# Moving the loads of x from the chunk boundary to the middle of a chunk, with one beta buffer fewer

## The chip, the cores and the metric

The kernel runs on the 8 cores of one Trainium2 chip; each core takes one sequence of the batch. The metric is the device time in microseconds (us) of the slowest core. A core has TensorE (PE, matmuls), VectorE (DVE), ScalarE (ACT), GpSimd (POOL) and SyncE (SP). Each works through its own instructions in order. SP and ACT also issue DMAs from their own instruction streams; a DMA that waits for a semaphore holds up what stands behind it on the same engine.

## The reference

One layer with two branches on a layer norm of x, where x is (8, 4096, 1024) in float32:

```python
xn = layernorm(x)
# branch 1 (H = 1536)
gate = xn @ Wg.T
u    = xn @ Wi.T
y    = causal_depthwise_conv4(u) + conv_b
ig   = sigmoid(y @ lru_Wi.T + bi); rg = sigmoid(y @ lru_Wg.T + bg)
alpha = exp(-8 * softplus(lam) * rg)
beta  = sqrt(1 - alpha**2 + 1e-6)
h[t]  = alpha[t] * h[t-1] + beta[t] * ig[t] * y[t]      # scan over time
a = (gelu(gate) * h) @ Wo.T
# branch 2: xr, xk = token shifts of xn with mu_r, mu_k
f = sigmoid(xr @ W_r.T) * (square(relu(xk @ W_k.T)) @ W_v.T)
out = x + a + f
```

## The kernel before, in words

A core holds x transposed, 1024 rows (8 tiles of 128 partitions) by 4096 time steps, and takes the time in 8 chunks of T = 512 columns (`NCH = 8`). All activations of a chunk stay in SBUF. Weights come through a ring of nine slots. In chunk 0 they are loaded as float32, cast on DVE (line 269) and written back to memory as bfloat16 by POOL (line 273); later chunks load that copy (line 280), one weight block per group of matmuls (line 290). SP issues all weight loads, as soon as the slot's last reader is done.

The instructions are planned in Python in program order. `P.op` puts each on its engine's list and works out which semaphores it has to wait for: a reader waits for the last writer of a buffer, a writer for its readers. `t_x`, `t_beta` and so on are these trackers. So the order of the calls is the order on each engine. A DMA load of x tile j for chunk c+1 goes into `x_sb`, which holds two chunks; it waits until chunk c-1's output tile j, stored from the same place, has left.

For each chunk c the order is:

- **B** (`plan_B`): 12 groups for u (PE, then a copy from PSUM to `u_bf` on ACT, line 415, over PSUM banks 2, 3, 0, 1 in turn), the convolution on DVE (lines 421 to 430) into `y_bf`, 8 groups for W_r with tanh on ACT, 12 groups for the gate with gelu on ACT.
- **C1, first half** (`plan_c1`, j = 0 to 5): two groups of 12 matmuls for each j and a tanh each, into `ti_hf` and `trg_hf`.
- **E1 woven with C2** (`plan_e1`, 8 units; `plan_c2`, 6 units). E1: 8 matmuls with W_k, relu (line 512) and square (line 515) on ACT. C2, for tile j: on ACT alpha = Exp (line 476), then into beta Square (line 479), Ln (line 482) and Exp (line 485); on DVE (ti + 1) * beta (line 489), which is the one reader of beta; a product on POOL (line 493; on DVE in chunk 0); the scan on DVE (line 497); another product (line 504). `alpha2`, `beta2` and `igs2` have three buffers each, chosen by `rot3` (j modulo 3).
- **`mid()`**, for chunks 0 to 6: the statistics and normalization of chunk c+1. `plan_casts` makes from each x tile a bf16 copy on DVE (line 334) and a bf16 square on ACT (line 337), three buffers each. `plan_A` sums both over the partitions with one-row matmuls on PE (lines 349 and 353, 16 matmuls), works out mean and rstd in one-row instructions on ACT and DVE (lines 356 to 370), spreads them with matmuls (lines 373 and 376) and normalizes and shifts on DVE and POOL (lines 384 to 405).
- **C1, second half** (j = 6 to 11), then **E2 woven with C2** (`plan_e2`: matmuls with W_v, two DVE instructions, lines 524 and 528).
- **D** (`plan_D`): 8 groups with Wo, an addition into x on DVE (line 562), and the store of the output tile, issued on ACT (line 567).

The eight loads of x for chunk c+1 (line 581) are issued on ACT at the top of the loop over chunks, ahead of `plan_B(c)`, so right behind the output stores of chunk c-1. x of chunk 0 is loaded by SP before the loop.

Of the kernel before, what the change touches and what calls it, by code (L numbers as in the profile page):

```python
# [5 lines left out]
F32 = mybir.dt.float32  # L6
# [103 lines left out]
def build_program(S, T):  # L110
    NCH = S // T
# [20 lines left out]
    def sb(name, shape, dt):  # L132
        return stack.enter_context(nc.sbuf_tensor(name, shape, dt))
# [11 lines left out]
    ka_bf = sb("ka_bf", [128, ND * T], BF16)  # L145
    alpha2 = sb("alpha2", [128, 3 * T], F32)
    xbh2 = sb("xbh2", [128, 2 * T], F32)
    beta2 = sb("beta2", [128, 3 * T], F32)
    igs2 = sb("igs2", [128, 3 * T], F32)
    scr2 = sb("scr2", [128, 2 * T], F32)  # L150
    diff2 = sb("diff2", [128, 2 * T], F32)
# [24 lines left out]
    P = Prog()  # L176
# [8 lines left out]
    t_ti = [Tr() for _ in range(NH)]  # L185
# [4 lines left out]
    t_ka = [Tr() for _ in range(ND)]  # L190
    t_alpha = [Tr() for _ in range(3)]
    t_xbh = [Tr() for _ in range(2)]
    t_beta = [Tr() for _ in range(3)]
    t_igs = [Tr() for _ in range(3)]
    t_s2 = [Tr() for _ in range(2)]
    t_diff = [Tr() for _ in range(2)]
# [15 lines left out]
    def xv(cc, j):  # L212
        b = ((cc % 2) * ND + j) * T
        return x_sb[:, b:b + T]
# [9 lines left out]
    def tile(t_buf, j):  # L224
        return t_buf[:, j * T:(j + 1) * T]

    def rot(buf, i):
        return buf[:, (i % 2) * T:((i % 2) + 1) * T]
# [4 lines left out]
    def rot3(buf, i):  # L233
        return buf[:, (i % 3) * T:((i % 3) + 1) * T]
# [49 lines left out]
    def mm_group(ps_i, slot, K, rhs_views, rhs_trs, extra_reads=()):  # L284
        nk = K // 128
        rsv = ring_view(slot, K)
        for kh in range(nk):
# [10 lines left out]
         reads=[], writes=[t_cv], sem="cd0", inc=16)  # L298
    for j in range(ND):
        P.op("sync",  # L300
             lambda e, o=xv(0, j), ap=x_d.ap()[j * 128:(j + 1) * 128, 0:T]:
             e.dma_start(o, ap),
             reads=[], writes=[t_x[0][j]], sem=f"xd{j}", inc=16)
    P.op("vector", lambda e: e.memset(ones_bf[:], 1.0), writes=[t_ones])
    P.op("vector", lambda e: e.memset(ones_r[:], 1.0), writes=[t_onesr])
    t_cb = Tr()
# [8 lines left out]
         reads=[t_cv], writes=[t_sh])  # L315
    P.op("scalar", lambda e: e.activation(s_half[:], s_half[:], AF.Ln, bias=1.0),
         reads=[], writes=[t_sh])
    P.op("scalar", lambda e: e.activation(s_half[:], s_half[:], AF.Copy, scale=-4.0),
         reads=[], writes=[t_sh])
    P.op("scalar", lambda e: e.activation(bi_h[:], cv_sb[:, 72:84], AF.Copy, scale=0.5),  # L320
         reads=[t_cv], writes=[t_bih])
    P.op("scalar", lambda e: e.activation(bg_h[:], cv_sb[:, 84:96], AF.Copy, scale=0.5),
         reads=[t_cv], writes=[t_bgh])
# [8 lines left out]
    def plan_casts(cc, j):  # L332
        P.op("vector", lambda e, o=rot3(xbf4, j), i=xv(cc, j):
             e.tensor_copy(o, i),
             reads=[t_x[cc % 2][j]], writes=[t_xbf[j % 3]])
        P.op("scalar", lambda e, o=rot3(sq4, j), i=xv(cc, j):
             e.activation(o, i, AF.Square),
             reads=[t_x[cc % 2][j]], writes=[t_sq[j % 3]])
# [115 lines left out]
    def plan_CE(c, mid=None):  # L454
        def plan_c1(j):
            P.scope = f"C1_{c}_{j}"
            pi = (4, 6, 2)[j % 3]
            pr = (5, 7, 3)[j % 3]
            s = fetch_weight("lwi", j, c)
            mm_group(pi, s, H, y_views, t_y)  # L460
            P.op("scalar", lambda e, o=tile(ti_hf, j), p=psum[pi],
                 b=bi_h[:, j:j + 1]:
                 e.activation(o, p[:, :], AF.Tanh, bias=b, scale=0.5),  # L463
                 reads=[t_ps[pi], t_bih], writes=[t_ti[j]])
            s = fetch_weight("lwg", j, c)
            mm_group(pr, s, H, y_views, t_y)
            P.op("scalar", lambda e, o=tile(trg_hf, j), p=psum[pr],
                 b=bg_h[:, j:j + 1]:
                 e.activation(o, p[:, :], AF.Tanh, bias=b, scale=0.5),  # L469
                 reads=[t_ps[pr], t_bgh], writes=[t_trg[j]])  # L470

        def plan_c2(j):
            P.scope = f"C2_{c}_{j}"
            sh = s_half[:, j:j + 1]
            P.op("scalar", lambda e, o=rot3(alpha2, j), i=tile(trg_hf, j),
                 sh=sh: e.activation(o, i, AF.Exp, bias=sh, scale=sh),  # L476
                 reads=[t_trg[j], t_sh], writes=[t_alpha[j % 3]])
            P.op("scalar", lambda e, o=rot3(beta2, j), i=rot3(alpha2, j):
                 e.activation(o, i, AF.Square),  # L479
                 reads=[t_alpha[j % 3]], writes=[t_beta[j % 3]])  # L480
            P.op("scalar", lambda e, o=rot3(beta2, j), i=rot3(beta2, j):
                 e.activation(o, i, AF.Ln, bias=cb[:, 0:1], scale=-1.0),  # L482
                 reads=[t_cb], writes=[t_beta[j % 3]])
            P.op("scalar", lambda e, o=rot3(beta2, j), i=rot3(beta2, j):
                 e.activation(o, i, AF.Exp, bias=cb[:, 2:3], scale=0.5),  # L485
                 reads=[t_cb], writes=[t_beta[j % 3]])
            P.op("vector", lambda e, o=rot3(igs2, j), i=tile(ti_hf, j),
                 b=rot3(beta2, j):
                 e.scalar_tensor_tensor(o, i, 1.0, b, ALU.add, ALU.mult),  # L489
                 reads=[t_ti[j], t_beta[j % 3]], writes=[t_igs[j % 3]])  # L490
            pe_ = "vector" if c == 0 else "gpsimd"
            P.op(pe_, lambda e, o=rot(xbh2, j), i=rot3(igs2, j),
                 y=tile(y_bf, j): e.tensor_mul(o, i, y),  # L493
                 reads=[t_igs[j % 3], t_y[j]], writes=[t_xbh[j % 2]])
            P.op("vector", lambda e, o=rot3(igs2, j), a=rot3(alpha2, j),
                 b=rot(xbh2, j), i=hc[:, j:j + 1]:
                 e.tensor_tensor_scan(o, a, b, i, ALU.mult, ALU.add),  # L497
                 reads=[t_alpha[j % 3], t_xbh[j % 2], t_hc],
                 writes=[t_igs[j % 3]])
            P.op(pe_, lambda e, o=hc[:, j:j + 1],  # L500
                 i=rot3(igs2, j)[:, T - 1:T]: e.tensor_copy(o, i),
                 reads=[t_igs[j % 3]], writes=[t_hc])
            P.op(pe_, lambda e, o=tile(gg_bf, j), h=rot3(igs2, j):
                 e.tensor_mul(o, o, h),  # L504
                 reads=[t_igs[j % 3]], writes=[t_gg[j]])

        def plan_e1(j):
            P.scope = f"E1_{c}_{j}"
            s = fetch_weight("wk", j, c)
            mm_group(0 + j % 2, s, D, xk_views, t_xk)  # L510
            P.op("scalar", lambda e, o=rot(scr2, j), p=psum[0 + j % 2]:
                 e.activation(o, p[:, :], AF.Relu),  # L512
                 reads=[t_ps[0 + j % 2]], writes=[t_s2[j % 2]])
            P.op("scalar", lambda e, o=tile(ka_bf, j), i=rot(scr2, j):
                 e.activation(o, i, AF.Square, scale=0.7071067811865476),
                 reads=[t_s2[j % 2]], writes=[t_ka[j]])

        def plan_e2(j):
            P.scope = f"E2_{c}_{j}"
            s = fetch_weight("wv", j, c)  # L520
            mm_group(2 + j % 2, s, D, ka_views, t_ka)
            P.op("vector", lambda e, o=rot(scr2, j), i=tile(tf_hf, j),
                 p=psum[2 + j % 2]:
                 e.scalar_tensor_tensor(o, i, 1.0, p[:, :], ALU.add,  # L524
                                        ALU.mult),
                 reads=[t_tf[j], t_ps[2 + j % 2]], writes=[t_s2[j % 2]])
            P.op("vector", lambda e, o=xv(c, j), i=rot(scr2, j):
                 e.tensor_add(o, o, i),
                 reads=[t_s2[j % 2]], writes=[t_x[c % 2][j]])

        def weave(aa, bb):
            out = []
            na, nb = len(aa), len(bb)
            i = k = 0
            while i < na or k < nb:
                if i < na:
                    out.append(aa[i]); i += 1
                if k < nb:
                    out.append(bb[k]); k += 1
            return out  # L540

        for j in range(6):
            plan_c1(j)
        for unit in weave([(plan_e1, j) for j in range(ND)],
                          [(plan_c2, j) for j in range(6)]):
            unit[0](unit[1])
        if mid is not None:
            mid()
        for j in range(6, NH):
            plan_c1(j)  # L550
        for unit in weave([(plan_e2, j) for j in range(ND)],
                          [(plan_c2, j) for j in range(6, NH)]):
            unit[0](unit[1])
# [18 lines left out]
    plan_A(0)  # L572

    for c in range(NCH):
        if c + 1 < NCH:
            for j in range(ND):
                P.op("scalar",
                     lambda e, o=xv(c + 1, j),
                     ap=x_d.ap()[j * 128:(j + 1) * 128,
                                 (c + 1) * T:(c + 2) * T]:  # L580
                     e.dma_start(o, ap),
                     reads=[], writes=[t_x[(c + 1) % 2][j]],
                     sem=f"xd{j}", inc=16)
        plan_B(c)

        def mid():
            for j in range(3):
                plan_casts(c + 1, j)
            plan_A(c + 1)
        plan_CE(c, mid if c + 1 < NCH else None)  # L590
        plan_D(c)
# [61 lines left out]
```

How the kernel before makes its waits and increments, by code:

```python
                def body(e):  # L98
                    for waits, fn, s, inc in entries:
                        for ws, wv in waits:
                            e.wait_ge(sems[ws], wv)
                        if fn is not None:
                            ins = fn(e)
                            ins.then_inc(sems[s], inc)
```

## Time and profile before

| | us |
|---|---|
| median of 2 runs | 2038.14 |
| the two runs | 2031.48 and 2044.80 |
| the profiled execution, own time | 2045.75 |
| its span on the slowest core (core 0) | 2044.2 |
| fastest core's span (core 5) | 2014.5 |
| granted clock of PE, mean on core 0 | 0.866 of full |
| PE busy, core 0 | 1555.6 |
| DVE busy | 928.5 |
| ACT busy | 732.2 |

How to read it: the span runs from the first to the last instruction of one core. Busy time leaves out DMA issues and waits. An idle time of an engine is put down to what released it. The landing time of a DMA runs from its issue to the moment at which its semaphore is raised. In the timelines `ACTq` and `SPq` are DMA issues by those engines, and the figures in square brackets are the idle time ahead of an instruction and its releaser. A matmul's start is measured; its end is modelled.

### The profile page before, as it was taken

Reading aid. Unit: us, or ns where it says so; the run is one execution under the profiler, and the core shown is the slowest. Engines: PE = TensorE matmul, PEld = TensorE weight load, DVE = VectorE, ACT = ScalarE, POOL = GpSimd, SP = SyncE. Lnnn points to the kernel's source line nnn. Section 1 sums busy time; section 2 is a strip of 40 time slices with the busy share of each in tenths; the row PEclk is TensorE's granted clock in tenths of the full one; section 3 lists DMA queues with packets and bytes.
Section 4 is the critical chain, followed back from the end, with each engine's and each line's share of the span. In section 5 each row is a group of like instructions: output and inputs, shape, how many; then the busy total and the mean of one; then the engine's idle time right before and its main releaser. Section 6 shows DMA issues by size and latency. Waiting matters only on the chain.

```text
span 2044.2 us, 22671 instructions; the slowest of 8 cores (2014.5 to 2044.2 us)
## 1 busy us (share of the span) xinstructions
PE 1555.6 (76%) x6304; PEld 636.7 (31%) x6304; DVE 928.5 (45%) x1256; ACT 732.2 (36%) x1110; POOL 343.1 (17%) x524
## 2 busy tenths in 40 slices
PE   1447343547987799679968798779968997979886
PEld 0112111213432244233423343224423342324332
DVE  7542336444316551465426561655146542656015
ACT  2112331401245422751364234542275136423452
POOL 0121001000013200321021201320032102120122
PEclk7879666859877899888999899789978998889998
DMA  4559432648532365235533364236523653335442
GB/s 114 185 183 306 144 93 83 225 123 284 149 104 67 98 211 155 75 114 183 170 106 90 120 210 134 68 98 211 155 70 112 190 169 106 87 120 166 138 118 76
DMA packets 117259, 286.78 MB, mean 140 GB/s; under 512 B 13712, under 2 KB 13712, under 8 KB 117136
## 3 DMA queue, kind: packets, MB, share of 16 engines
q1 hardware_dynamic: 93456, 228.69, 38.4%
q10 hardware_dynamic: 17280, 31.46, 4.3%
q0 software_dynamic: 6400, 25.17, 3.0%
q8 instruction: 55, 0.90, 0.2%
q14 instruction: 68, 0.56, 0.1%
HBM read 243.33 MB, written 41.94 MB: 140 GB/s over the span
## 4 chain that ended last, share of the span: by engine, by line
PE 57%; DVE 12%; issue 11%; ACT 9%; DMA 6%; POOL 4%; ACTq 1%; DVEq 0%; POOLq 0%; SPq 0%
PE pb L290 54%; POOL xbh L493 3%; DVE igs L497 2%; DVE igs L489 2%; DVE ring L269 2%; DMA ring<-lwg 1%; ACT alpha L476 1%; DVE scr L524 1%; ACT beta L482 1%; PE pb L349 1%; ACT beta L479 1%; DMA wg_s<-ring 1%; PE pb L353 1%; DMA wi_s<-ring 1%; ACT scr L512 1%
## 5 line engine op out<-in xcount | busy, mean ns | idle before, releaser
L290 PE MATMUL pb<-y_bf,ring 128*128 128x512 bf16 x2304 | 522.8, 390 | 46.3 <-DVE ring L269 46.2
L290 PE MATMUL pb<-xn_bf,ring 128*128 128x512 bf16 x1536 | 351.7, 388 | 48.0 <-DVE ring L269 44.7
L290 PEld LDWEIGHTS pb<-y_bf,ring 128*128 128x128 bf16 x2304 | 228.4, 100 | 345.5 <-issue 105.8
L489 DVE SCALAR_TENSOR_TENSOR igs<-ti_hf,beta 128x512 f32<-128x512 f16 x96 | 73.6, 767 | 457.8 <-ACT beta L485 457.7
L290 PE MATMUL pb<-ka_bf,ring 128*128 128x512 bf16 x512 | 168.2, 493 | 136.2 <-DVE scr L524 95.6
L290 PE MATMUL pb<-xk_bf,ring 128*128 128x512 bf16 x512 | 157.2, 468 | 125.1 <-ACT scr L512 68.6
L290 PEld LDWEIGHTS pb<-xn_bf,ring 128*128 128x128 bf16 x1536 | 151.0, 99 | 247.2 <-issue 91.4
L415 ACT ACTIVATE u_bf<-pb 128x512 bf16<-128x512 f32 x96 | 55.5, 600 | 437.7 <-PE pb L290 435.1
L497 DVE TENSOR_TENSOR_SCAN igs<-alpha,hc,xbh 128x512 f32<-128x512 f32 x96 | 123.3, 1284 | 146.0 <-POOL xbh L493 144.8
L290 PE MATMUL pb<-gg_bf,ring 128*128 128x512 bf16 x768 | 176.2, 390 | 16.7 <-DVE ring L269 15.3
L493 POOL TENSOR_TENSOR xbh<-igs,y_bf 128x512 f32<-128x512 f32 x84 | 96.9, 1153 | 538.0 <-DVE igs L489 538.0
L426 DVE SCALAR_TENSOR_TENSOR scr<-u_bf,cv_sb,scr 128x512 f32<-128x512 bf16 x192 | 144.2, 751 | 20.5 <-DVE scr L421 0.5
L290 PE MATMUL pb<-xr_bf,ring 128*128 128x512 bf16 x512 | 118.4, 390 | 41.1 <-DVE ring L269 37.7
L469 ACT ACTIVATE trg_hf<-pb,bg_h 128x512 f16<-128x512 f32 x96 | 66.0, 687 | 188.0 <-PE pb L290 188.0
L290 PEld LDWEIGHTS pb<-ka_bf,ring 128*128 128x128 bf16 x512 | 56.5, 116 | 243.6 <-issue 214.0
L463 ACT ACTIVATE ti_hf<-pb,bi_h 128x512 f16<-128x512 f32 x96 | 66.0, 687 | 181.8 <-PE pb L290 181.7
L290 PEld LDWEIGHTS pb<-xk_bf,ring 128*128 128x128 bf16 x512 | 54.5, 112 | 225.3 <-issue 195.4
L269 DVE CAST ring<-ring 128x1024 bf16<-128x1024 f32 (+1 forms) x80 | 63.1, 797 | 121.3 <-PE pb L290 70.0
L290 PEld LDWEIGHTS pb<-gg_bf,ring 128*128 128x128 bf16 x768 | 76.5, 100 | 118.0 <-issue 36.4
L433 POOL COPY u_bf<-u_bf 128x3 bf16<-128x3 bf16 x96 | 34.8, 363 | 421.9 <-DVE y_bf L430 398.1
L447 ACT ACTIVATE gg_bf<-pb 128x512 bf16<-128x512 f32 x96 | 57.3, 597 | 124.9 <-PE pb L290 116.6
L504 POOL TENSOR_TENSOR gg_bf<-gg_bf,igs 128x512 bf16<-128x512 bf16 x84 | 98.9, 1177 | 0.4 <-issue 0.4
(72 smaller groups left out, 1338.0 us busy)
## 6 DMA issues: line engine op xcount, KB each, us to landing
ring<-lwi_s SPq DMA_DIRECT2D x84, 384.0 KB, 3.1
ring<-lwg_s SPq DMA_DIRECT2D x84, 384.0 KB, 3.3
ring<-wi_s SPq DMA_DIRECT2D x84, 256.0 KB, 4.0
ring<-wg_s SPq DMA_DIRECT2D x84, 256.0 KB, 2.7
ring<-wo_s SPq DMA_DIRECT2D x56, 384.0 KB, 3.1
out<-x_sb ACTq DMA_DIRECT2D x64, 256.0 KB, 3.6
x_sb<-x ACTq DMA_DIRECT2D x56, 256.0 KB, 6.9
ring<-wr_s SPq DMA_DIRECT2D x56, 256.0 KB, 3.0
```

The lines of the kernel that those rows point to most:

```text
L269: P.op("vector", lambda e, o=rsv, i=stage: e.tensor_copy(o, i), reads=[t_ring[2 * q], t_ring[2 * q + 1]], writes=[t_ring[s]])
L290: return e.matmul(p[:, :], rsv[:, kh * 128:(kh + 1) * 128], v, start=st, stop=sp)
L415: e.activation(o, p[:, :], AF.Copy),
L426: e.scalar_tensor_tensor(o, i, w, s2, ALU.mult, ALU.add),
L433: e.tensor_copy(o, i),
L447: e.activation(o, p[:, :], AF.Gelu),
L463: e.activation(o, p[:, :], AF.Tanh, bias=b, scale=0.5),
L469: e.activation(o, p[:, :], AF.Tanh, bias=b, scale=0.5),
L489: e.scalar_tensor_tensor(o, i, 1.0, b, ALU.add, ALU.mult),
L493: y=tile(y_bf, j): e.tensor_mul(o, i, y),
L497: e.tensor_tensor_scan(o, a, b, i, ALU.mult, ALU.add),
L504: e.tensor_mul(o, o, h),
```

## The change

There are two edits. The loop that issues the loads of x for chunk c+1 on ACT moves from the top of the chunk loop into `mid()`, ahead of `plan_casts(c + 1, j)`. `mid()` stands between the two halves of C1 and runs for chunks 0 to 6, so the number of loads stays at 56. And `beta2` and `t_beta` get two buffers in place of three, chosen by j modulo 2 (`rot`).

```diff
-    beta2 = sb("beta2", [128, 3 * T], F32)
+    beta2 = sb("beta2", [128, 2 * T], F32)
...
-    t_beta = [Tr() for _ in range(3)]
+    t_beta = [Tr() for _ in range(2)]
...
-            P.op("scalar", lambda e, o=rot3(beta2, j), i=rot3(alpha2, j):
+            P.op("scalar", lambda e, o=rot(beta2, j), i=rot3(alpha2, j):
                  e.activation(o, i, AF.Square),
-                 reads=[t_alpha[j % 3]], writes=[t_beta[j % 3]])
+                 reads=[t_alpha[j % 3]], writes=[t_beta[j % 2]])
...
             P.op("vector", lambda e, o=rot3(igs2, j), i=tile(ti_hf, j),
-                 b=rot3(beta2, j):
+                 b=rot(beta2, j):
                  e.scalar_tensor_tensor(o, i, 1.0, b, ALU.add, ALU.mult),
-                 reads=[t_ti[j], t_beta[j % 3]], writes=[t_igs[j % 3]])
+                 reads=[t_ti[j], t_beta[j % 2]], writes=[t_igs[j % 3]])
...
     for c in range(NCH):
-        if c + 1 < NCH:
+        plan_B(c)
+
+        def mid():
             for j in range(ND):
                 P.op("scalar",
                      lambda e, o=xv(c + 1, j),
...
                      e.dma_start(o, ap),
                      reads=[], writes=[t_x[(c + 1) % 2][j]],
                      sem=f"xd{j}", inc=16)
-        plan_B(c)
-
-        def mid():
             for j in range(3):
                 plan_casts(c + 1, j)
             plan_A(c + 1)
```

## Rows read from the trace of the kernel before

**Rows 1.** The page: busy time of the engines, share of the span, instructions.

```profile
PE 1555.6 (76%) x6304; PEld 636.7 (31%) x6304; DVE 928.5 (45%) x1256; ACT 732.2 (36%) x1110; POOL 343.1 (17%) x524
```

**Rows 2.** Waits of TensorE, core 0: line, releaser, sum in us, times, longest.

```profile
PE pb L349 <- DVE xbf L334: 48.3, 7, 13.0
...
PE pb L290 <- ACT u_bf L415: 3.1, 4, 1.4
```

**Rows 3.** Timeline, boundary before chunk 4: start, duration (us), engine, line, operation, count.

```profile
1173.68 4.58 ACTq L581 DMA_DIRECT2D x_sb<-x  x8
...
1178.41 2.07 ACT L415 ACTIVATE u_bf<-pb 128x512 bf16<-128x512 f32 x4 [38.92 <-PE pb L290]
...
1172.14 21.24 PE L290 MATMUL pb<-xn_bf,ring 128*128 128x512 bf16 x96
```

**Rows 4.** Timeline of the middle of chunk 4: ACT, then TensorE.

```profile
1290.62 0.63 ACT L515 ACTIVATE ka_bf<-scr 128x512 bf16<-128x512 f32 x1
...
1294.35 0.63 PE L353 MATMUL pb<-sq,ones_bf 128*1 128x512 bf16 x1
...
1299.67 0.38 PE L353 MATMUL pb<-sq,ones_bf 128*1 128x512 bf16 x1
```

**Rows 5.** First x burst: timeline; line 581, cores 0, 1, 7 (ns min/median/max; landings us).

```profile
25.56 0.60 ACT L379 ACTIVATE rb_sb<-pb 128x512 f32<-128x512 f32 x1 [2.28 <-PE pb L376]
...
25.58 5.12 ACTq L581 DMA_DIRECT2D x_sb<-x  x8
...
L581 ACTq DMA_DIRECT2D x_sb<-x x8: 386/453/1093, 25.6 to 30.1; - x8
...
DMA to landing us min/median/max: 6.0/6.4/6.9
...
L581 ACTq DMA_DIRECT2D x_sb<-x x8: 334/451/452, 23.4 to 26.9; - x8
...
DMA to landing us min/median/max: 2.7/5.0/5.6
...
L581 ACTq DMA_DIRECT2D x_sb<-x x8: 334/451/452, 25.3 to 28.8; - x8
...
DMA to landing us min/median/max: 2.8/7.9/8.2
```

**Rows 6.** Timeline of SP's queue, middle of chunk 4.

```profile
1289.02 0.32 SPq L280 DMA_DIRECT2D ring<-lwi_s  x1
...
1310.42 0.32 SPq L280 DMA_DIRECT2D ring<-lwg_s  x1
```

**Rows 7.** Timeline of the middle of chunk 0: ACT, then TensorE.

```profile
300.29 0.63 ACT L515 ACTIVATE ka_bf<-scr 128x512 bf16<-128x512 f32 x1
...
301.59 0.38 PE L353 MATMUL pb<-sq,ones_bf 128*1 128x512 bf16 x1 [1.77 <-ACT sq L337]
...
306.38 0.38 PE L353 MATMUL pb<-sq,ones_bf 128*1 128x512 bf16 x1
```

**Rows 8.** Timeline of beta, chunk 4: ACT and DVE in each half.

```profile
1276.17 1.66 DVE L489 SCALAR_TENSOR_TENSOR igs<-ti_hf,beta 128x512 f32<-128x512 f16 x1 [0.32 <-ACT beta L485]
...
1282.33 0.63 ACT L479 ACTIVATE beta<-alpha 128x512 f32<-128x512 f32 x1
...
1353.85 0.63 ACT L479 ACTIVATE beta<-alpha 128x512 f32<-128x512 f32 x1
...
1354.68 0.68 DVE L489 SCALAR_TENSOR_TENSOR igs<-ti_hf,beta 128x512 f32<-128x512 f16 x1
...
1365.35 0.68 DVE L489 SCALAR_TENSOR_TENSOR igs<-ti_hf,beta 128x512 f32<-128x512 f16 x1
```

**Rows 9.** Line 581 on core 0, boundary in front of chunk 5: issues and landings.

```profile
L581 ACTq DMA_DIRECT2D x_sb<-x x8: 399/474/674, 1395.6 to 1399.8; - x8
...
DMA to landing us min/median/max: 4.6/6.9/9.8
```

**Rows 10.** Waits of TensorE on core 3, behind line 415.

```profile
PE pb L290 <- ACT u_bf L415: 10.9, 5, 4.3
```

More of the change, by code:

```diff
@@ L477, in plan_c2 @@
                  reads=[t_trg[j], t_sh], writes=[t_alpha[j % 3]])
-            P.op("scalar", lambda e, o=rot3(beta2, j), i=rot3(alpha2, j):
+            P.op("scalar", lambda e, o=rot(beta2, j), i=rot3(alpha2, j):
                  e.activation(o, i, AF.Square),
-                 reads=[t_alpha[j % 3]], writes=[t_beta[j % 3]])
-            P.op("scalar", lambda e, o=rot3(beta2, j), i=rot3(beta2, j):
+                 reads=[t_alpha[j % 3]], writes=[t_beta[j % 2]])
+            P.op("scalar", lambda e, o=rot(beta2, j), i=rot(beta2, j):
                  e.activation(o, i, AF.Ln, bias=cb[:, 0:1], scale=-1.0),
-                 reads=[t_cb], writes=[t_beta[j % 3]])
-            P.op("scalar", lambda e, o=rot3(beta2, j), i=rot3(beta2, j):
+                 reads=[t_cb], writes=[t_beta[j % 2]])
+            P.op("scalar", lambda e, o=rot(beta2, j), i=rot(beta2, j):
                  e.activation(o, i, AF.Exp, bias=cb[:, 2:3], scale=0.5),
-                 reads=[t_cb], writes=[t_beta[j % 3]])
+                 reads=[t_cb], writes=[t_beta[j % 2]])
             P.op("vector", lambda e, o=rot3(igs2, j), i=tile(ti_hf, j),
-                 b=rot3(beta2, j):
+                 b=rot(beta2, j):
                  e.scalar_tensor_tensor(o, i, 1.0, b, ALU.add, ALU.mult),
-                 reads=[t_ti[j], t_beta[j % 3]], writes=[t_igs[j % 3]])
+                 reads=[t_ti[j], t_beta[j % 2]], writes=[t_igs[j % 3]])
             pe_ = "vector" if c == 0 else "gpsimd"
```

## The prediction, made before the change was run

> **What bounds the kernel now.** The page first: TensorE (PE) is busy 76% of the span [rows 1], so a quarter of the span is PE waiting, and a change counts where it lengthens or shortens such a wait. Next the waits of PE on the slowest core, core 0. The largest sum stands behind the casts at line 269, which only chunk 0 has, the one chunk that casts weights. The two rows that this change can touch are small: 48.3 us in seven waits of the first statistics matmul (line 349), and 3.1 us in four waits behind the copies of u (line 415) [rows 2]. Then the timeline at the two places between which the loads of x move.
>
> The first place is the boundary between two chunks. ACT issues the eight loads there in 4.58 us, and only then copies the first four u tiles, back to back, at 1178.41. PE meanwhile runs 96 matmuls in 21.24 us without a gap [rows 3]: it has four PSUM banks to fill, and the first comes free just in time. So the loads cost ACT some 4.6 us there and PE next to nothing.
>
> The second is the middle of a chunk, at `mid()`. ACT's last activation before it starts at 1290.62. DVE is the later one: the statistics wait for its first cast of x [rows 2], which stands behind the scans in DVE's queue. The first matmul on a square (line 353) starts at 1294.35 and the eighth at 1299.67 [rows 4]. PE stands still before these, and the 144 matmuls of the second half of C1 (12 groups of 12) are queued behind them. This stretch is on the path that sets the end.
>
> **The change, part by part.** Removed from the boundary: eight DMA issues per chunk in front of the u copies, seven times. What it returns is at most the waits of PE behind line 415, 3.1 us in all [rows 2]. ACT's other 4.6 us per boundary only move the convolution on DVE earlier, and PE does not wait for it. At the start of chunk 0 nothing is returned: PE waits there for the casts at line 269. I take -3.1 us; the bounds are 0 and -3.1.
>
> Added in the middle: the same eight issues, now directly in front of the work that reads x. ACT's queue then holds eight issues, three squares that wait for landings, and behind them the other squares, the statistics rows, the copy of the rstd broadcast and the tanh of C1. DVE's queue holds the casts of x, and behind them the normalization, the token shift and the x updates of E2. PE's holds the statistics matmuls and the second half of C1; POOL's holds its half of the normalization. SP's weight loads wait for ring slots that PE frees. All of them move later together, so what the squares lose, PE loses.
>
> How much is that? No load of x is issued in the middle now, so I take the bursts of the same eight loads elsewhere. I count from the moment at which the last activation ahead of the burst starts, because an issue does not wait for the activation ahead of it to end: at the start of the kernel the activation at 25.56 took 0.60 us, and the first issue went out at 25.58 [rows 5]. The burst most like the middle is the one at the start of chunk 0: no wait for output stores, and a nearly idle weight queue. On core 0 its eight loads are issued in 5.12 us from 25.6 on and the landings take 6.0 to 6.9 us; on core 1 the eight are issued from 23.4 to 26.9 and land after 2.7 to 5.6 us; on core 7 from 25.3 to 28.8, after 2.8 to 8.2 us [rows 5]. In the middle of a chunk SP issues one weight load at 1289.02 and the next only at 1310.42 [rows 6], so the queue is quiet there too.
>
> Three things can hold the statistics back. A square takes 0.63 us (line 515's form [rows 4]), with about 0.12 us of hand-over to PE, so 0.75 us.
> - The first landing. Core 0: 6.0 + 0.75 = 6.75 us after the start of the burst, where the matmul now starts 1294.35 - 1290.62 = 3.73 us after it. Late by 3.0.
> - ACT's own issuing. Core 1: the last issue (0.45 us) ends 26.9 + 0.45 - 23.4 = 3.95 after the first, + 0.75 = 4.7, late by 1.0. Core 0: 5.12 + 0.75 = 5.9, late by 2.1.
> - The last landing. The eighth square's matmul now starts 1299.67 - 1290.62 = 9.05 us after, so it is late by (landing of the last - 8.3). Core 0: at most 30.1 + 6.9 - 25.6 = 11.4, so at most 3.1; core 1: 26.9 + 5.6 - 23.4 = 9.1, 0.8; core 7: 28.8 + 8.2 - 25.3 = 11.7, 3.4.
>
> That is 1.0 (core 1), 3.0 (core 0), 3.4 (core 7) per middle; I take 3.0, the slowest core's own burst, and one timeline for chunks 1 to 6. Chunk 0 has its middle too, where DVE is early: the first and eighth matmuls on squares start 1.30 and 6.09 us after the last activation [rows 7]. The same sums give 6.75 - 1.30 = 5.5 on core 0; core 1 gives 9.1 + 0.75 - 6.09 = 3.8, core 7 gives 6.4.
>
> The Trainium skill ("DMA: Bandwidth & Descriptors", section "Anatomy of one DMA — SWDGE (gpsimd) path") puts a DMA at about 2.0 us fixed plus its bytes over 436 GB/s, as an estimate 2.6 us for one such load and 6.8 us for eight. Core 1's first landing agrees with it; core 0's first and the last ones of all three cores do not, and there the measurements decide. By that rule no landing would bind, only the issuing; the second rival below is this case, worked from rows.
>
> The clock does not change this sum. PE is at the lower of its two levels (1.2 GHz) at the first statistics matmuls already: 0.63 us in the row at 1294.35 against 0.38 in the one at 1299.67 [rows 4], so a longer wait ahead of them has no faster clock to lose.
>
> The third buffer of beta is taken away: the Square of tile j must wait until DVE has read beta of tile j-2. In the first half this is always past: the tightest Square starts at 1282.33, and the read of two tiles before ended at 1276.17 + 1.66 = 1277.83. In the second half it bites: a Square at 1353.85 has to wait for the read at 1354.68 + 0.68 = 1355.36, 1.5 us late, and the one after it about as much. But the first is used only at 1365.35, when ACT's three steps (about 2.3 us) have long ended [rows 8]. The time until that read hides it. 0 us.
>
> Sum against the profiled execution (2045.75 us): 6 x 3.0 + 5.5 - 3.1 = +20.4, so 2066.2, a factor 1.010. This execution stands at the upper of the two runs around the median of 2038.14; on the median the sum is **2058.5 us**.
>
> **The rivals.**
> - Little is exposed. The loads land as on core 1, or faster still: 6 x 1.0 + 3.8 - 3.1 = +6.7, 2045. For it: other cores' first landings of 2.7 and 2.8 us. Against it: core 0 and core 7 in the same burst.
> - Only core 0's issuing is exposed, with landings as early as on core 1: 6 x 2.1 + (5.12 + 0.75 - 1.30) - 3.1 = +14, 2052. For it: in chunks 1 to 6 a first landing below 5.1 us and a last one below 10.4 are enough, and two of three cores show the first, one the second.
> - The burst meets traffic. At the boundary in front of chunk 5 the last load landed 1399.8 + 9.8 - 1395.6 = 14.0 us after the first issue [rows 9]: 5.7 us per middle, 8.7 in chunk 0: 6 x 5.7 + 8.7 - 3.1 = +40, 2078. From a last landing at 14.1 us on it is slower by over 2%. Against it: SP's quiet queue. For it: the cores share memory, and the other cores may be loading.
> - Beta bites. If DVE's queue stopped hiding it, 1.5 + 1.6 us in each of 8 chunks come on top: +25, 2083.
> - Not slower. The boundary returns more than the middle costs. Core 3 loses 10.9 us there, 4.3 in one wait [rows 10]. With this gain and core 1's landings: 6 x 1.0 + 3.8 - 10.9 = -1, 2037. It decides where the boundary waits exceed the sum of the seven middles. Against it: core 0, the slowest, shows only 3.1.
>
> **How the numbers follow.** Chances: the forecast (+17 to +30) 0.45; only the issuing 0.2; little exposed 0.12; traffic 0.15, of which 0.09 beyond 2%; beta 0.03; not slower 0.05. The range runs from just below the rival of little exposure to the traffic rival: 2042 to 2078. A measurement of this kernel can tell about 2% from no change. Faster by over 2% 0.01, within 2% 0.87, slower by over 2% 0.12: the forecast is a loss, but one inside that bound.
>
> **What the changed kernel's profile would show.** Right: the squares (line 337) and the casts (line 334) wait for a DMA into x_sb; the first statistics matmul waits some 3 us longer, the eighth matmul on a square starts 12 us after line 515 instead of 9; the first u copy starts straight behind the output stores and the waits behind line 415 are gone; the gap of the Squares at line 479 appears only in the second half, with the same spacing of line 489. Wrong: no DMA wait in the middle, landings above 9 us there, a longer wait of PE behind line 512 (beta in the first half), or fewer than 144 matmuls' worth of C1 moved with the statistics.

## The result

The changed kernel is slower, by less than forecast: the ratio of its time to that of the kernel before is 1.0049, 95% interval 1.0038 to 1.0061. The medians are 2046.06 us (43 runs) and 2035.91 us (42 runs), so about +10 us where +20 was forecast. The time lies inside the stated range; the change is half as large as forecast. In some executions of either kernel all cores of a die ran slower at a lower granted clock; the ratios here and below leave these out, the medians and counts do not.

The spans of the profiled executions moved unevenly. Core 0, the slowest before, became faster; core 7 took its place. First the spans and mean granted clocks of these two cores in the changed kernel, then the waits of TensorE on core 7 (line, releaser, sum in us, times, longest):

```profile
core 0: 2036.9 us, clock 0.879
...
core 7: 2046.2 us, clock 0.872
```

```profile
PE pb L349 <- DVE xbf L334: 61.0, 13, 13.0
...
PE pb L376 <- ACT rows L370: 13.6, 8, 1.7
...
PE pb L349 <- ACT sq L337: 8.1, 1, 8.1
```

The waits in front of the matmuls on the casts (line 349) sum to 61.0 + 8.1 us here; in the kernel before they are 49.5 us on the same core and 48.3 us on core 0 ([rows 2]). They are also more in number, fourteen in place of seven, because later tiles are waited for as well. The waits behind the copies of u (line 415) are gone from the list on every core.

Core 0's place before was chance. In chunk 1 of that execution its gate matmuls ran slower than they do in the changed kernel. This row is the kernel before, from the timeline of TensorE on core 0:

```profile
530.96 25.42 PE L290 MATMUL pb<-xn_bf,ring 128*128 128x512 bf16 x96
```

The same 96 matmuls in the changed kernel, core 0:

```profile
526.58 21.10 PE L290 MATMUL pb<-xn_bf,ring 128*128 128x512 bf16 x96
```

Nothing waits in either stretch; the mean granted clock was 0.81 from 515 to 593 us before, and 1.00 from 515 to 575 us in the changed kernel. Cores 0 and 1 lost 13.6 us each in the W_r, gate and first C1 matmuls of this one chunk; no core did in the profile of the kernel with only the beta edit (below). Of the profiles of the other kernels only that of experiment 4 has such stretches, in chunks 0 and 7 and on the four cores of the same die, so it belongs to an execution and not to a kernel. Without its 13.6 us core 0 would have spanned 2030.6 us, and the slowest core would have been core 3, with 2036.7 us: the core of [rows 10], which waits longest at the boundaries.

So the chunks are better compared as a mean over the cores. In the table C1a and C1b are the two halves of C1, and the stats are the sixteen statistics matmuls (lines 349 and 353). The table is worked out from the starts of the matmuls: a stage runs from its first matmul to the first of the next stage, in us, mean of 8 cores in one profiled execution each. "Beta only" is the first experiment, "best" the fifth.

```
                                beta only   before   changed   best
chunk 0, E1 (up to the stats)        81.7     81.7      88.7    81.6
chunk 0, C1 first half               41.5     42.7      42.4    42.4
chunks 1-6, u groups                134.6    134.4     125.8   125.8
chunks 1-6, W_r, gate, C1a          398.8    402.3     398.8   398.8
chunks 1-6, E1 (up to the stats)    206.8    205.9     215.4   205.8
chunks 1-6, stats to C1b             64.9     66.9      70.3    70.4
chunks 1-6, C1b                     196.1    196.4     197.6   196.0
```

It shows three movements: +7.0 us in chunk 0's middle, +9.5 us ahead of the statistics in the six others (and 3.4 us more from there to C1b), -8.6 us in the u groups. A second profile of the changed kernel (experiment 9) has 212.9 us where this one has 215.4, so the second of these is known to a few us only.

**The middle.** Timeline of the middle of chunk 4 on core 7, the changed kernel: ACT, then TensorE; below it the eight loads (line 583 now), with the landings in us.

```profile
1282.54 0.63 ACT L515 ACTIVATE ka_bf<-scr 128x512 bf16<-128x512 f32 x1
1282.61 4.90 ACTq L583 DMA_DIRECT2D x_sb<-x  x8
1287.62 1.15 ACT L337 ACTIVATE sq<-x_sb 128x512 bf16<-128x512 f32 x2 [4.44 <-DMA x_sb<-x]
...
1288.39 0.60 PE L353 MATMUL pb<-sq,ones_bf 128*1 128x512 bf16 x1
...
1294.64 0.38 PE L353 MATMUL pb<-sq,ones_bf 128*1 128x512 bf16 x1
```

```profile
L583 ACTq DMA_DIRECT2D x_sb<-x x8: 346/438/1030, 1282.6 to 1286.5; - x8
...
DMA to landing us min/median/max: 4.7/6.4/6.9
```

These lines stand against [rows 4]. The matmuls on the first and the eighth square start 5.85 and 12.1 us after line 515, where they started 3.73 and 9.05 us after it. But this is one of the late ones. Over 6 middles and 8 cores the two are 5.1 and 10.5 us (before: 3.7 and 8.7). The medians of the bursts, over all 56, are 3.9 us of issuing, 3.5 us to the first landing and 9.2 us to the last, all counted from the first issue.

The middle of chunk 0, core 7, against [rows 7]: ACT, then TensorE. The first of the eight loads goes out 0.02 us after the start of the last activation, and the two matmuls start 6.8 and 12.1 us after it in place of 1.3 and 6.1.

```profile
299.52 0.63 ACT L515 ACTIVATE ka_bf<-scr 128x512 bf16<-128x512 f32 x1
299.54 5.06 ACTq L583 DMA_DIRECT2D x_sb<-x  x8
...
306.28 0.63 PE L353 MATMUL pb<-sq,ones_bf 128*1 128x512 bf16 x1
...
311.65 0.38 PE L353 MATMUL pb<-sq,ones_bf 128*1 128x512 bf16 x1
```

**The boundary.** The same place as [rows 3], core 7: ACT copies the first u tile as soon as PE has it, and the 96 matmuls take 21.10 us.

```profile
1165.95 0.60 ACT L415 ACTIVATE u_bf<-pb 128x512 bf16<-128x512 f32 x1 [32.99 <-PE pb L290]
...
1163.95 21.10 PE L290 MATMUL pb<-xn_bf,ring 128*128 128x512 bf16 x96
```

### The profile page after: what moved, and what is told of

Its sections match the earlier page's. It is cut to its first block, busy times and chain, and to the rows that moved or that the text cites. A ratio compares the mean times of both kernels' runs of the same rounds, so it can differ in the third digit from the quotient of the medians.

```text
span 2046.2 us, 22737 instructions; the slowest of 8 cores (2031.3 to 2046.2 us)
## 1 busy us (share of the span) xinstructions
PE 1537.8 (75%) x6304; PEld 632.0 (31%) x6304; DVE 927.5 (45%) x1256; ACT 736.7 (36%) x1110; POOL 343.1 (17%) x524
## 4 chain that ended last, share of the span: by engine, by line
PE 57%; ACT 12%; DVE 11%; issue 10%; DMA 6%; POOL 3%; ACTq 1%; DVEq 0%; POOLq 0%; SPq 0%
PE pb L290 55%; POOL xbh L493 2%; DMA x_sb<-x 2%; ACT alpha L476 2%; ACT beta L482 2%; DVE ring L269 2%; ACT scr L512 2%; DVE igs L489 2%; ACT beta L479 2%; DVE scr L524 1%; DMA wi_s<-ring 1%; DVE igs L497 1%; DMA wg_s<-ring 1%; PE pb L349 1%; DVE scr L426 1%
## 5 line engine op out<-in xcount | busy, mean ns | idle before, releaser
L290 PE MATMUL pb<-y_bf,ring 128*128 128x512 bf16 x2304 | 516.9, 387 | 44.6 <-DVE ring L269 44.3
L290 PE MATMUL pb<-xn_bf,ring 128*128 128x512 bf16 x1536 | 343.9, 382 | 45.5 <-DVE ring L269 45.4
```

What stands on the lines that cost most here:

```text
L290: return e.matmul(p[:, :], rsv[:, kh * 128:(kh + 1) * 128], v, start=st, stop=sp)
```

## The experiments

Each ratio is to the kernel before, run on the same chip. The texts in the boxes were on record before the kernel ran.

### 1. The beta ring alone

```diff
-    beta2 = sb("beta2", [128, 3 * T], F32)
+    beta2 = sb("beta2", [128, 2 * T], F32)
```

`t_beta` and the uses of `beta2` likewise; the loads stay at the boundary.

> The kernel before with two beta buffers in place of three, and nothing else. Theory (the loss is the exposed loads, the shorter beta ring costs nothing): ratio to the kernel before 1.000, within 0.1%; the Squares at line 479 of the second half start some 1.5 us later and nothing else moves. Rival (the ring costs what the prediction priced it at, 3.1 us in each chunk): 1.012.

Ratio 1.0005 (0.9979 to 1.0031). The rival is out. Core 3 of this kernel also shows the boundary at its worst, at chunk 1: ACT, then TensorE.

```profile
484.49 8.96 ACTq L581 DMA_DIRECT2D x_sb<-x  x8
493.61 2.06 ACT L415 ACTIVATE u_bf<-pb 128x512 bf16<-128x512 f32 x4 [77.87 <-issue]
...
483.03 7.40 PE L290 MATMUL pb<-xn_bf,ring 128*128 128x512 bf16 x32
494.46 15.79 PE L290 MATMUL pb<-xn_bf,ring 128*128 128x512 bf16 x64 [4.03 <-ACT u_bf L415]
```

ACT is busy with issuing until 493.5. PE fills four banks (32 matmuls) and then waits 4.03 us for the first. Behind this wait nine matmuls run at the lower clock level, and the 96 take 27 us in place of 21. Windows of the same core ahead of the wait, behind it and later; the third figure from the end of a row is the granted clock:

```profile
485.00:490.00 5.00, 4.91 (x23) 2.08 (x22) 0.00 (x0) 0.00 (x0) 0.00 (x0) 1.00 1.07 311
494.00:499.00 5.00, 4.54 (x14) 1.77 (x15) 4.14 (x7) 2.27 (x5) 0.37 (x1) 0.66 1.02 340
500.00:509.00 9.00, 9.00 (x43) 4.01 (x42) 7.81 (x12) 3.27 (x6) 1.13 (x3) 1.00 0.67 221
```

### 2. The loads behind plan_B

```diff
     for c in range(NCH):
+        plan_B(c)
         if c + 1 < NCH:
             for j in range(ND):
                 P.op("scalar",
...
                      sem=f"xd{j}", inc=16)
-        plan_B(c)
```

> The kernel before with three beta buffers, the eight loads of x still issued on ACT, but after plan_B(c) in place of ahead of it: neither at the boundary nor in the middle. It measures what the boundary alone gives back. Theory (averaged over the cores, the first u groups of chunks 1 to 6 lose about 8 us to ACT's issuing there): ratio 0.996, about -8 us, and stretches of 20.9 us for the 96 matmuls of u in every chunk. Rival (the boundary gives back only the 3.1 us of waits that core 0 showed, the rest of the difference is clock): 0.9985.

Ratio 0.9993 (0.9978 to 1.0009), above both expectations, with the rival's 0.9985 still inside the interval. The boundary did what the theory said: the u groups of chunks 1 to 6 sum to 125.8 us. But chunk 0's first half of C1 took 48.7 us in place of 42.7 (41.5 in the kernel with only the beta edit). DMA is full there: busy 97% at 317 GB/s from 120 to 215 us in the kernel with only the beta edit. Windows of core 0, kernel with the beta edit only, then with the loads behind B (the columns are length, busy time and count by engine, granted clock, DMA share, GB/s):

```profile
120.00:215.00 95.00, 72.61 (x311) 28.60 (x309) 24.48 (x31) 22.49 (x35) 18.94 (x41) 0.99 0.97 317
```

```profile
120.00:215.00 95.00, 69.98 (x287) 27.39 (x287) 24.61 (x32) 19.98 (x31) 18.70 (x40) 0.94 0.95 313
```

In the same 95 us PE starts 24 matmuls fewer. The 2 MB of x at 317 GB/s are 6.6 us, which is about the loss of 6.0 to 7.2. So the burst is not hidden there: with the DMA engines full of weights in chunk 0's first half, the loads of x come on top.

### 3. Chunk 0's loads back at the top

```diff
+        if c == 0:
+            load_x()
         plan_B(c)
 
         def mid():
-            for j in range(ND):
-                P.op("scalar",
...
+            if c > 0:
+                load_x()
```

`load_x` holds the eight loads as they stood in `mid`.

> The changed kernel, but the loads for chunk 1 are issued at the top of chunk 0 again; those for chunks 2 to 7 stay in the middle. Theory (chunk 0's middle costs 6 to 7 us, the six others about 2 each, since in chunk 0 no scan on DVE covers the first microseconds): ratio to the kernel before 1.0015 to 1.002. Rival (the seven middles cost alike, 2.7 us each): 1.0035 to 1.004.

Ratio 1.0017 (1.0001 to 1.0033), as the theory said. The difference to the changed kernel, 0.0032 of 2036 us, is 6.5 us: the price of chunk 0's middle, give or take 4 us by the two intervals. The profiles agree (87.7 to 88.7 us against 81.5 in the first row of the table).

### 4. Half loads in the middle

```diff
             for j in range(ND):
-                P.op("scalar",
-                     lambda e, o=xv(c + 1, j),
...
+                for hf in range(2):
+                    P.op("scalar",
+                         lambda e, o=xv(c + 1, j)[:, hf * (T // 2):(hf + 1) * (T // 2)],
...
+                         reads=[], writes=[(t_x, t_xh)[hf][(c + 1) % 2][j]],
+                         sem=f"{('xd', 'xe')[hf]}{j}", inc=16)
```

The casts and squares of a tile read both trackers, `t_x` and the new `t_xh`.

> The changed kernel with each load of x in the middle split into two of half the columns: 16 issues, the same bytes, in rows half as long. Theory (in the six later middles the time that ACT spends on issuing holds back the squares, 3.9 us for eight): issuing takes 7 to 8 us, the first matmul on a square starts 8 to 9 us after line 515 in place of 5.0, and the kernel takes about 7 x 3.5 = 25 us more than the changed one: ratio to before 1.015 to 1.019. Rival (the landing of the last load is what binds): the last landing stays at 9 to 10 us and the ratio at 1.005 to 1.008.

Ratio 1.0146 (1.0118 to 1.0175), just below the theory's span, which its interval overlaps, and clear of the rival's. The first matmul on a square starts 8.75 us after line 515 (mean of chunks 1 to 6), as the theory had it. Timeline of the middle of chunk 4, core 0: ACT, then TensorE (the squares are line 338 here, their matmuls line 354, the casts' line 350).

```profile
1282.21 7.76 ACTq L586 DMA_DIRECT2D x_sb<-x  x16
1290.13 2.19 ACT L338 ACTIVATE sq<-x_sb 128x512 bf16<-128x512 f32 x4 [7.36 <-issue]
...
1285.70 0.58 PE L350 MATMUL pb<-xbf,ones_bf 128*1 128x512 bf16 x1 [5.57 <-DVE xbf L335]
1290.90 0.59 PE L354 MATMUL pb<-sq,ones_bf 128*1 128x512 bf16 x1 [4.62 <-ACT sq L338]
```

The first tile has been there since before 1285.7, when PE uses DVE's cast of it. The square comes only when ACT has issued all sixteen. The last landing moved from 9.2 to only 10.3 us after the first issue (medians). So the issuing time on ACT is a cost of its own, about 0.48 us for each DMA, at either size.

### 5. The version that beats both

```diff
+        if c == 0:
+            load_x()
         plan_B(c)
+        if 0 < c < NCH - 1:
+            load_x()
```

`load_x` holds the eight loads, on ACT; nothing is loaded in `mid`, and there are three beta buffers.

> Three beta buffers; the loads for chunk 1 at the top of chunk 0, where PE waits for other things, those for chunks 2 to 7 on ACT right behind plan_B(c). Theory (the boundary of each of six chunks costs about 1.5 us of TensorE, and the loads behind B in chunk 0 cost 7.2 us in the run before this one because the DMA engines are full there): 96 matmuls of u in 20.9 us, chunk 0's first half of C1 back at 42 us in place of 48.7, ratio 0.9957, up to 0.998 if the spreading matmuls of the middles fall at the lower clock level. Rival (the boundary gives back only 3 us, as one core showed): 0.9985.

Ratio 0.9963 (0.9949 to 0.9976), median 2026.1 us. The middles are back at 3.70 us to the first square's matmul in chunks 1 to 6 (means of 8 cores), chunk 0's first half of C1 at 42.4 us, and the boundary stays free. Timeline of ACT around the loads of chunk 4, core 5:

```profile
1208.51 6.57 ACTq L581 DMA_DIRECT2D x_sb<-x  x8
1215.18 0.69 ACT L463 ACTIVATE ti_hf<-pb,bi_h 128x512 f16<-128x512 f32 x1 [6.14 <-PE pb L290]
```

ACT is away for 6.6 us here too. But a C1 group takes PE 2.6 us and the groups turn over six banks, so no wait comes of it.

### 6. The loads in the middle, on SP

```diff
         def mid():
             for j in range(ND):
-                P.op("scalar",
+                P.op("sync",
```

> The changed kernel with the eight loads at the same spot of the program order but on SP. SP's queue has no activations in it and runs ahead, as far as the weight ring lets it, so the loads go out some 20 to 30 us before the middle, in chunk 0 too. Theory (what costs is that issue and landing lie between the last activation and the squares): no wait for a landing of x is left, the first matmul on a square is back at 3.7 us after line 515 (1.3 in chunk 0), and the boundaries stay free: ratio 0.9955 to 0.998. Rival (the loads in the middle cost by taking DMA time from the weights there): the weight loads ahead of C1's second half come late and the ratio stays above 1.002.

Ratio 0.9983 (0.9954 to 1.0013): the centre lies just above what the theory gave. The rival (1.002 or above) is out. No wait for x is left in the middle: the first square's matmul starts 3.6 us after line 515 on every core in chunks 1 to 6, and 1.29 us after it in chunk 0. The same spot of the program means another time on another queue. SP had run ahead of PE and issued the loads 30 to 36 us before the statistics.

### 7. On SP, but no earlier than before

```diff
-                P.op("scalar",
+                P.op("sync",
...
-                     reads=[], writes=[t_x[(c + 1) % 2][j]],
+                     reads=[t_ka[ND - 1]], writes=[t_x[(c + 1) % 2][j]],
```

`t_ka[ND - 1]` is written by line 515 of the last E1 unit, so SP waits for it.

> The same, but SP issues the loads only when line 515 of the last E1 unit is done, so that ACT is freed of the issuing and the landings stay exposed. Theory (first landing and ACT's issuing are nearly equal, 3.5 and 3.9 us after the first issue, and the last landing binds at 9.2): the start moves by 0.6 us, ACT's share vanishes, and the middles cost as much as in the changed kernel or up to 0.5 us more each: ratio 1.004 to 1.006. Rival (ACT's issuing alone holds the squares): 1.3 us less per middle, 1.000 to 1.001.

Ratio 1.0136 (1.0107 to 1.0165): both expectations missed; this cost more than the change itself. ACT is free of the issuing, and yet the first square's matmul still starts 5.4 us after line 515 (5.1 in the changed kernel) and the eighth 11.6 (10.5). Core 0's middle of chunk 4, the loads and the squares that wait for them:

```profile
L583 SPq DMA_DIRECT2D x_sb<-x x8: 328/328/333, 1283.8 to 1287.5; - x8
...
DMA to landing us min/median/max: 2.8/4.2/5.9
```

```profile
1286.66 2.12 ACT L337 ACTIVATE sq<-x_sb 128x512 bf16<-128x512 f32 x3 [3.05 <-DMA x_sb<-x]
1289.66 0.63 ACT L337 ACTIVATE sq<-x_sb 128x512 bf16<-128x512 f32 x1 [0.88 <-DMA x_sb<-x]
```

The burst starts 0.8 us after line 515 in place of 0.07, and the last landing comes 9.5 us after the first issue (median) in place of 9.2, so the eighth square is about 1 us later: it follows the last landing. To C1's second half it is 1.3 us in each of the seven middles (in chunks 1 to 6 it starts 17.7 us after line 515 in place of 16.3), 9 us in all, and the mean span of the cores is 8.4 us longer. The measured ratio lies some 18 us above the changed kernel's, and half of that is not explained by these two profiles; against the second profile of the changed kernel (experiment 9, mean span 2032.6 us) it would be 14 us. Cores 1, 2 and 4 have the latest single landings (core 1 up to 14.1 us after the first issue, in chunks 0 and 1) and the three longest spans; why it is these cores was not settled.

The edit also did something that the expectation left out. SP now stands still until line 515, and the weight loads behind the burst stand with it. Timeline of SP on core 0:

```profile
1283.80 4.02 SPq L583 DMA_DIRECT2D x_sb<-x  x8
1287.96 0.33 SPq L280 DMA_DIRECT2D ring<-lwi_s  x1
1288.44 0.54 SPq L280 DMA_DIRECT2D ring<-lwg_s  x1
```

Nine weight loads go out between 1287.96 and 1293.4, while x is landing. In the changed kernel SP issues one on this core at 1278.02 and the next at 1299.28. So the run changes more than the engine that issues the loads of x, and the late landings may come from the weight loads; no run separates the two.

### 8. Half loads at the boundary

```diff
         if c + 1 < NCH:
             for j in range(ND):
-                P.op("scalar",
...
+                for hf in range(2):
+                    P.op("scalar",
...
         plan_B(c)
```

> The kernel before with each load of x at the boundary split in two, 16 issues with the same bytes; three beta buffers, nothing in the middle. Theory (the fifth u group waits for the bank that ACT frees only behind the issues): the wait in front of the 33rd of the 96 matmuls grows from 1.2 us by the 3.9 us of the eight further issues, and the clock falls to its lower level for some matmuls behind it: 5 to 6 us in each of six boundaries, ratio 1.015 to 1.019. Rival (ACT's issuing hides behind the four banks, as the prediction had it): below 1.004.

The edit is that of experiment 4, made in the kernel before. Ratio 1.0142 (1.0112 to 1.0171), from three executions, just below the theory's span and clear of the rival's. Core 0, boundary in front of chunk 4: ACT, then TensorE (lines are one further).

```profile
1171.77 9.12 ACTq L584 DMA_DIRECT2D x_sb<-x  x16
...
1170.24 7.14 PE L291 MATMUL pb<-xn_bf,ring 128*128 128x512 bf16 x32
1181.90 17.00 PE L291 MATMUL pb<-xn_bf,ring 128*128 128x512 bf16 x63 [4.51 <-ACT u_bf L416]
```

The u groups of chunks 1 to 6 sum to 162.2 us in place of 134.4: 4.6 us for each boundary, where the theory had 5 to 6. The wait lies in front of the 33rd matmul, where the fifth group needs the first bank. So the boundary was never free of cost; with eight loads it was near the point at which the four banks run out.

### 9 to 11. The change again, with three betas, and the best order with two

The ninth is the changed kernel itself, the tenth the changed kernel with the three beta buffers of before, the eleventh experiment 5 with two.

> The changed kernel itself, on one chip with the two below. Theory: 1.005, as in the runs that gave the result; the middles at 5.0 us to the first and 10 us to the eighth matmul on a square on most cores.

> The changed kernel with three beta buffers. Theory (the shorter ring costs nothing here either): within 0.1% of the changed kernel, 1.005. Rival (the ring costs only where the middles are late, which the run of the ring alone could not show): 1.002 or below.

> Loads for chunk 1 at the top, the others behind plan_B(c), with the two beta buffers of the change. Theory: like the same order with three buffers, 0.996, so that the smaller buffer can be had without the loss. Rival (the ring costs): 0.999 or above.

All on one chip: 1.0057 (1.0043 to 1.0071), 1.0045 (1.0031 to 1.0059), 0.9977 (0.9967 to 0.9988). The first repeats the result, with the middles at 5.0 and 10.3 us to the first and the eighth matmul on a square. The second says that the third beta buffer would return 0.1% at most here, which the intervals do not tell from nothing. The third is faster than both kernels, with less memory, though by less than expected: it lies between the theory's 0.996 and the rival's 0.999, and its interval holds neither. It lies 0.0014 above the fifth, whose interval it overlaps. All three pairs lean the same way by 0.05 to 0.14%; a cost of beta of some 2 us is neither shown nor excluded, one of 25 us is.

## Why the prediction was wrong

The mechanism held, and the sum had two mis-sized terms that both pushed it up: the six middles and the boundary. In us, by differences of the measured ratios times 2036:

| term | forecast | measured | from |
|---|---|---|---|
| chunk 0's middle | +5.5 | +6.5 | changed (1.0049) less experiment 3 (1.0017) |
| the six other middles | +18.0 | +11 | changed less experiment 5 (0.9963), less the 6.5 |
| the boundary | -3.1 | -7.5 | experiment 5 |
| beta | 0 | 0 to 2 | experiments 1, 10, 11 |
| sum | +20.4 | +10 | |

The last column makes the parts add up to the whole. Each difference of two ratios carries 3 to 5 us of uncertainty. Experiments 9 and 11, on one chip, give 9.8 us for the six middles in place of 11, and the stage table gives 7.0 us, some 13 us and 8.6 us for the three parts.

- **"I take 3.0, the slowest core's own burst."** This is the step that failed first. Of three bursts at the start it took core 0's, with a first landing of 6.0 us, because this core was the slowest. But it was the slowest by a low stretch of its clock in chunk 1, which says nothing of its loads, and its first landing was the exception: on the seven other cores the first load of that same burst landed after 2.5 to 3.5 us. Core 5, for one, in the kernel before:

```profile
L581 ACTq DMA_DIRECT2D x_sb<-x x8: 334/451/451, 23.7 to 27.2; - x8
...
DMA to landing us min/median/max: 2.5/5.3/6.7
```

In the middles the first landing came after 3.5 us (median) and behind the end of ACT's issuing in only 15 of 56. What is left by the prediction's own sums is ACT's issuing (3.9 + 0.75 - 3.7, late by 1.0 us) and the last landing (0.07 + 9.2 + 0.75 - 8.7, late by 1.3 us). Measured as means over chunks 1 to 6 and the cores, the first square's matmul is 1.5 us late, the eighth 1.8 us and C1's second half 1.9 us, where the ratios give 1.8 us per middle in place of 3.0. The burst of core 1 [rows 5], used for the rival, was the better stand-in for the landings. Per middle the rival "only core 0's issuing is exposed" (2.1 us) came nearest. In the total "little is exposed" did, 2045 us against 2046.06, and that is luck: it has the middles and the boundary both too small, and they cancel.
- **"I take -3.1 us; the bounds are 0 and -3.1."** The bound of -3.1 was wrong. It took the return of the boundary from the waits of one core, while [rows 10] already showed 10.9 us on another, and the time is that of the slowest of eight. And it counted the wait alone. Summed over chunks 1 to 6 the u groups shrank by 17.6 us on core 3 and by 8.6 us in the mean, where the waits behind line 415 are 5.6 us in the mean of the eight cores. Behind a wait of 4 us, PE also ran nine matmuls at its lower clock level (experiment 1). "PE next to nothing" read one boundary of [rows 3], where the bank came free just in time; experiment 8 shows that there was no margin.
- **"The time until that read hides it. 0 us"** (beta) held: experiment 1. On core 0 in chunk 4 the last two Squares of the second half start 1.6 and 1.7 us later there than in the kernel before, counted from C1's second half, and the six reads of line 489 start at the same times to 0.1 us, as the prediction had it.
- **Chunk 0's middle** was right in kind (no scan covers the first microseconds there) and nearly in size.
- **"The clock does not change this sum"** held, as far as the profiles show. The level at the first statistics matmul was the lower one, as said. The stretch from the statistics to C1 did grow from 66.9 to 70.3 us over six chunks, but what grew is the part up to the sixteenth statistics matmul, from 32.0 to 35.2 us, of which 2.1 us are waits between these matmuls, so landings. The two spreading matmuls of line 376 run at the lower level in 23 of 48 middles, and did so in 25 before. Experiment 5 has as long a stretch (70.4) for another reason: nothing waits for x there, but the spreading matmuls are at the lower level in 42 of 48 middles, and 11.1 of the 15 steps between statistics matmuls are in the mean, in place of 9.8. So some 3.5 us of what that order could return are lost to the clock. Why the level differs between these kernels has not been tested.
- By the fit of the Trainium skill ("DMA: Bandwidth & Descriptors", section "Anatomy of one DMA — SWDGE (gpsimd) path") the estimates were 2.6 us for one load and 6.8 us for eight. The Trainium skill gives this fit for DMAs issued from GpSimd; the loads here are issued on ACT. For eight it is short: the last landing came after 9.2 us, with SP's queue quiet, so that a landing did bind. The 2.6 us agree with the earliest first landings in the middles (2.7 us) and are below the median of 3.5.

## What to carry to other kernels

A load may sit in a compute engine's queue only where that engine has time for the issuing and the data has time to land: at the boundary it failed the first, in the middle both, and behind plan_B, where six banks cover ACT, neither, except in chunk 0, where the DMA engines are full of weights (experiment 2). When a time is the slowest of eight cores, read both the cost and the return of a change on all eight, and ask first whether the slowest core of the one profiled execution is slow for a reason that the change touches. A wait that shows as 1 us with four buffers ahead of it is not small but at its threshold; doubling the suspected cost, as in experiment 8, shows where it stands. And moving a DMA to another engine's queue moves what stands behind it there as well: in experiment 6 the loads went out 30 us early, in experiment 7 nine weight loads went out late.

## What the runs showed of the hardware

- Issuing costs ACT 0.48 us for each DMA of 128 rows, the same for 256 KB (8 in 3.9 us) and for 128 KB (16 in 7.7 us), medians over 56 bursts each.
- ACT's first issue does not wait for the activation ahead of it: 0.02 and 0.07 us lie between their starts in the two middles shown.
- Eight loads of 256 KB land within 9.2 us with SP's queue quiet in chunks 1 to 6 (median of 56 bursts), 2 MB at 228 GB/s, and within 13.8 us in the kernel before (median of its 56 bursts, 48 of them at boundaries, among weight loads).
- In the profiled execution of the kernel before the granted clock of cores 0 and 1 was 0.81 for about 100 us of nearly dense matmuls (490 to 590 us on core 0; 25.42 in place of 21.10 us for 96), while cores 2 and 3 show 1.00 and 0.98 from 490 to 580 us. In experiment 4's profile it is 0.81 on cores 2 and 3 from 1902 to 1960 us. No wait explains it. With the time of the slowest core as the metric, such a stretch is worth as much as the whole change.
- Behind a wait of 4.03 us nine matmuls ran at the lower clock level (0.43 us from start to start in place of 0.22), and the granted clock of those 5 us is 0.66 (experiment 1).
